# Map stores and local loads on GpSimd's queue, reordered loads, later statistics, and local attention normalised by row sums

## The edit

Four things are done. The stores of the centre, row and column maps move from SyncE's queue to GpSimd's, and the second image's mean, deviation, root and normalisation stand later among the groups. In window attention the first value windows and the one-hots go from ScalarE's queue to SyncE's, behind the first strip. The local attention's loads go from SyncE to GpSimd. In local attention the exponential writes its row sums, the probabilities are multiplied by their reciprocals ahead of the transposes, the product by ones and the reciprocal of its result fall away, and the weighing of the last tile stands before the transposes of this one.

```diff
...
-                    aug = lambda g, h, rows: sc["caug"][g * HPG + h, rows, b * PIX:(b + 1) * PIX]
-                    flat = lambda part: part.rearrange("p s t r c -> p (s t r c)")
-                    wait_all_evacuated(sp, b * NG + c_end)
-                    for g in range(NHG):
-                        for h in range(HPG):
-                            sp.dma_start(aug(g, h, slice(0, HD)), flat(cmap[h * HD:(h + 1) * HD, g, :, :, :, :])).then_inc(c_stored, 16)
-                    for g in range(NHG):
-                        wait_all_evacuated(sp, b * NG + c_end + SROWS * (g + 1))
-                        for h in range(HPG):
-                            sp.dma_start(aug(g, h, slice(HD, HD + WROWS)), flat(rowsc[h * WROWS:(h + 1) * WROWS, g, :, :, :, :])).then_inc(r_stored, 16)
-                    for g in range(NHG):
-                        wait_all_evacuated(sp, b * NG + w_start + WW // XG * (g + 1))
-                        for h in range(HPG):
-                            sp.dma_start(aug(g, h, slice(HD + WROWS, AUG)), flat(colsc[h * WCOLS:(h + 1) * WCOLS, g, :, :, :, :])).then_inc(w_stored, 16)
...
                     nc.gpsimd.memset(naug[AUG // 32 * 32:P, :, :, :], 0.0).then_inc(padded, 1)
+                for b in range(IMGS):
+                    aug = lambda g, h, rows: sc["caug"][g * HPG + h, rows, b * PIX:(b + 1) * PIX]
+                    flat = lambda part: part.rearrange("p s t r c -> p (s t r c)")
+                    wait_all_evacuated(g_, b * NG + c_end)
+                    for g in range(NHG):
+                        for h in range(HPG):
+                            g_.dma_start(aug(g, h, slice(0, HD)), flat(cmap[h * HD:(h + 1) * HD, g, :, :, :, :])).then_inc(c_stored, 16)
+                    for g in range(NHG):
+                        wait_all_evacuated(g_, b * NG + c_end + SROWS * (g + 1))
+                        for h in range(HPG):
+                            g_.dma_start(aug(g, h, slice(HD, HD + WROWS)), flat(rowsc[h * WROWS:(h + 1) * WROWS, g, :, :, :, :])).then_inc(r_stored, 16)
+                    for g in range(NHG):
+                        wait_all_evacuated(g_, b * NG + w_start + WW // XG * (g + 1))
+                        for h in range(HPG):
+                            g_.dma_start(aug(g, h, slice(HD + WROWS, AUG)), flat(colsc[h * WCOLS:(h + 1) * WCOLS, g, :, :, :, :])).then_inc(w_stored, 16)
...
-                            if i == c_start + 1:
+                            if i == c_start + 9:
                                 deviation(b + 1)
-                            if i == c_start + 5:
+                            if i == c_start + 13:
                                 variance(b + 1)
-                            if i == c_start + 7:
+                            if i == c_end + 1:
                                 inverse(b + 1)
-                            if i == c_end + 1:
+                            if i == c_end + 3:
                                 normalise(b + 1, 0)
-                            if i == c_end + 5:
+                            if i == c_end + 7:
                                 normalise(b + 1, 1)
...
-                        if b + 1 < IMGS and i == c_start + 6:
+                        if b + 1 < IMGS and i == c_end:
                             root(b + 1)
...
-                        if b + 1 < IMGS and i == c_start:
+                        if b + 1 < IMGS and i == c_start + 8:
                             group_mean(b + 1)
-                        if b + 1 < IMGS and i == c_start + 4:
+                        if b + 1 < IMGS and i == c_start + 12:
                             group_deviation(b + 1)
...
                 sp.dma_start(ident[:, :], io["ident"]).then_inc(ld_w, 16)
                 load_strip(0)
+                load_values(sp, 0)
                 load_res(0)
+                for m in range(1, NV):
+                    load_values(sp, m)
                 load_strip(1)
+                for g in range(NHG):
+                    load_onehots(nc, io, sp, naug[1], g, ld_h[1])
                 load_res(1)
...
             @block.scalar
             def _(a):
-                for m in range(NV):
-                    load_values(a, m)
-                for g in range(NHG):
-                    a.wait_ge(padded[1][g], 1)
-                    load_onehots(nc, io, a, naug[1], g, ld_h[1])
...
-                sp.dma_start(inputs[4][:, :], io["ident"]).then_inc(l_ld_w, 16)
-                sp.wait_ge(zeroed, 64)
-                for half in range(2):
-                    sp.wait_ge(stored[half], 16 * NSTORE * 2)
-                for c in range(LBUF):
-                    load_local(nc, io, sc, sp, inputs, l_ld, c)
-                body(NI - 1)
+                peeled(sp, NI, body)
...
+                g.wait_ge(l_consts, 3)
+                g.dma_start(inputs[4][:, :], io["ident"]).then_inc(l_ld_w, 16)
+                g.wait_ge(zeroed, 64)
+                for half in range(2):
+                    g.wait_ge(stored[half], 16 * NSTORE * 2)
+                for c in range(LBUF):
+                    load_local(nc, io, sc, g, inputs, l_ld, c)
...
-        rden = sb("lrden", [P, CT, TILE])
+        rowsum = sb("lrowsum", [TILE, 2, LHEADS])
+        rinv = sb("lrinv", [TILE, 2, LHEADS])
...
             def _(sp):
-                for half in range(2):
-                    sp.wait_ge(p_stored[half], 16 * 9 * NI)
                 for c in range(NCHUNK):
                     sp.wait_ge(normed, (c + 1) * TPC)
                     sp.dma_start(chan(sc["lo"])[:, :, c * CHUNK:(c + 1) * CHUNK], o[:, c % 2, :, :]).then_inc(stored[c % 2], 16)
-                    if c + LBUF < NCHUNK:
-                        load_local(nc, io, sc, sp, inputs, ld, c + LBUF)
                 for half in range(2):
                     sp.wait_ge(stored[half], 16 * NI)
+
+            @block.gpsimd
+            def _(g):
+                for half in range(2):
+                    g.wait_ge(p_stored[half], 16 * 9 * NI)
+                for c in range(NCHUNK - LBUF):
+                    g.wait_ge(normed, (c + 1) * TPC)
+                    load_local(nc, io, sc, g, inputs, ld, c + LBUF)
...
                 def transposes(n):
                     tile = n % TPC
-                    ge(t, (expd, (n + 1) * LHEADS),
+                    ge(t, (divided, n + 1),
                        (t_out, n - 1))
...
                     for h in range(LHEADS):
                         at = h % 2 * LHD
-                        for part, w in ((0, val[:, c % LBUF, tile, h * LHD:(h + 1) * LHD]), (1, ones[0:LKEY, :])):
-                            last = nc.tensor.matmul(acc[at:at + LHD, tile % 2, part, h // 2 * TILE:(h // 2 + 1) * TILE], w,
-                                                    probT[:, tile % 2, h, :], start=True, stop=True, tile_position=(0, at))
+                        last = nc.tensor.matmul(acc[at:at + LHD, tile % 2, 0, h // 2 * TILE:(h // 2 + 1) * TILE], val[:, c % LBUF, tile, h * LHD:(h + 1) * LHD],
+                                                probT[:, tile % 2, h, :], start=True, stop=True, tile_position=(0, at))
                     last.then_inc(weighed, 1)
...
                 for n in range(NT):
                     if n + 1 < NT:
                         scores(n + 1)
-                    transposes(n)
                     if n:
                         weigh(n - 1)
+                    transposes(n)
                 weigh(NT - 1)
...
                     for at in range(LHEADS):
                         nc.scalar.activation(prob[:, tile % 2, at, :], sm[:, tile % 2, at // 2, at % 2, :], ACT.Exp,
-                                             bias=bias[:, tile % 2, at:at + 1], scale=SCALE).then_inc(expd, 1)
+                                             bias=bias[:, tile % 2, at:at + 1], scale=SCALE, accum_out=rowsum[:, tile % 2, at:at + 1]).then_inc(expd, 1)
...
                 def finish(n):
                     c, tile = divmod(n, TPC)
                     half = c % 2
-                    ge(v, (weighed, n + 1),
-                       (normed, n))
-                    nc.vector.reciprocal(rden[:, :, :], acc[:, tile % 2, 1, 0:CT * TILE].rearrange("p (c q) -> p c q", c=CT)).then_inc(inverted, 1)
-                    ge(v, (inverted, n + 1))
+                    ge(v, (weighed, n + 1))
                     if tile == 0:
                         ge(v, (stored[half], c // 2 * 16))
-                    nc.vector.tensor_tensor(o[:, half, :, tile * TILE:(tile + 1) * TILE],
-                                            acc[:, tile % 2, 0, 0:CT * TILE].rearrange("p (c q) -> p c q", c=CT),
-                                            rden[:, :, :], ALU.mult).then_inc(normed, 1)
+                    nc.vector.tensor_copy(o[:, half, :, tile * TILE:(tile + 1) * TILE],
+                                          acc[:, tile % 2, 0, 0:CT * TILE].rearrange("p (c q) -> p c q", c=CT)).then_inc(normed, 1)
+
+                def divide(n):
+                    x = n % 2
```

(27 more changed lines are left out.)

## The computation

```python
# group norm, then 7x7 window attention (8 heads of 32), added to the image
k_map, q_map, v_map = (proj(Wk), proj(Wq), proj(Wv))          # 1x1 projections of _gn(x)
logits = einsum('bndl,bndkl->bnkl', kc, patches(q_map) + rel) # rel: row part and column part
x = x + einsum('bnkl,bndkl->bndl', softmax(logits, axis=2), patches(v_map))
# tokens: layer norm, then projections for global and local attention
# local attention: 4 heads of 64, a window of 5 neighbouring tokens
scores = einsum('bshd,bswhd->bshw', q, k_win) / sqrt(hd)
attn = softmax(where(valid, scores, -inf), axis=-1)
o = einsum('bshw,bswhd->bshd', attn, v_win)
# behind it: global attention (8 heads), fusion, feed-forward, top-2 of 8 experts
```

## Where the time went without the edit

| | |
|---|---|
| time, median of 3 runs | 4712.17 us (4705.97 to 4713.87) |
| profiled execution, its own time | 4709.84 us |
| span of the profile | 4707.9 us, mean granted TensorE clock 0.945 |
| busy: TensorE, VectorE, ScalarE, GpSimd | 4177.4, 3100.2, 2461.3, 492.9 us |
| VectorE, reciprocal of 112x4 (window attention) | 178 ns |
| ScalarE, reading a row sum behind an exponential (window attention) | 212 ns |
| SyncE, issuing the first local loads | 1116.25 to 1145.74 us |
| SyncE, issuing the stores of the last two projection chunks | 1145.79 to 1164.18 us |

### Its profile

How to read it: one execution, slowest core, us unless ns; L and a number is a source line. 1 busy time by engine, 2 the same in 40 slices (tenths; PEclk the granted TensorE clock), 3 DMA queues, 4 the chain that set the end, 5 groups by cost and what they waited for, 6 DMA issues and landing times. The chain is left out here.

```text
span 4707.9 us, 92392 instructions
## 1 busy us (share of the span) xinstructions
PE 4177.4 (89%) x31712; PEld 2404.4 (51%) x31712; DVE 3100.2 (66%) x5586; ACT 2461.3 (52%) x4172; POOL 492.9 (10%) x398
## 2 busy tenths in 40 slices
PE   6759899897769999999999999999996888865995
PEld 4536666565634444444444444455552444434994
DVE  3237677664977777777777777777772677764333
ACT  1116566454425555555555555555553566654662
POOL 1000000000000000000000000000001466632331
PEclk9979999898979999999999999999997999987996
DMA  3444444266450020200202020110003222215336
GB/s 131 130 114 96 96 105 104 96 209 213 144 127 30 31 59 32 59 31 33 59 32 59 31 59 31 44 47 31 32 31 101 77 89 92 78 46 154 118 91 196
DMA packets 290183, 392.81 MB, mean 83 GB/s; under 512 B 84755, under 2 KB 264783, under 8 KB 280946
## 3 DMA queue, kind: packets, MB, share of 16 engines
q1 hardware_dynamic: 264554, 290.09, 23.1%
q10 hardware_dynamic: 13480, 69.22, 3.6%
q0 software_dynamic: 11776, 28.14, 1.7%
HBM read 193.42 MB, written 193.85 MB: 82 GB/s over the span
## 5 line engine op out<-in xcount | busy, mean ns | idle before, releaser
L1546 ACT ACTIVATE kprob<-kscore 128x896 f32<-128x896 f32 x1400 | 1278.2, 917 | 948.2 <-PE kscore L1500 948.2
L1576 DVE TENSOR_REDUCE kpart<-kmps 128x1 f32<-128x448 f32 x2744 | 1581.1, 621 | 254.6 <-PE kmps L1484 248.3
L1510 PE MATMUL kacc<-kprob,kvs 128*64 128x448 f32 x5600 | 1305.7, 543 | 10.0 <-ACT kprob L1546 10.0
L1484 PE MATMUL kmps<-kks,kqs 96*64 96x448 f16 x5488 | 927.4, 359 | 27.2 <-DMA kvs<-scratch_gv 25.9
L1500 PE MATMUL kscore<-kqs,kks 97*64 97x448 f16 x5600 | 775.4, 354 | 14.8 <-DMA kqs<-kmt 7.8
L1484 PEld LDWEIGHTS kmps<-kks,kqs 96*64 96x64 f16 x5488 | 323.3, 109 | 499.9 <-DVE kpart L1576 213.4
L1500 PEld LDWEIGHTS kscore<-kqs,kks 97*64 97x64 f16 x5600 | 328.9, 110 | 452.0 <-issue 321.0
L1510 PEld LDWEIGHTS kacc<-kprob,kvs 128*64 128x64 f32 x5600 | 384.9, 137 | 236.0 <-ACT kprob L1546 103.3
L674 PE MATMUL hscore<-hnaug,hcaug 128*112 128x280 f32 x896 | 250.7, 424 | 64.3 <-DMA hcaug<-scratch_caug 23.6
L1594 DVE COPY kaccs<-kacc 128x448 f32<-128x448 f32 x56 | 35.0, 625 | 304.9 <-PE kacc L1510 304.9
L619 ACT COPY hprobT<-htps 100x448 f32<-100x448 f32 x224 | 117.7, 533 | 206.6 <-PE htps L689 205.4
(11 more groups left out here) (267 smaller groups left out, 5137.3 us busy)
## 6 DMA issues: line engine op xcount, KB each, us to landing
scratch_xrows<-kfill ACTq DMA_DIRECT2D x56, 1040.0 KB, 3.9
ext<-scratch_xrows SPq DMA_DIRECT2D x56, 260.0 KB, 3.0
hcaug<-scratch_caug SPq DMA_DIRECT2D x28, 462.0 KB
cy<-scratch_yrows SPq DMA_DIRECT2D x28, 448.0 KB, 11.8
hnaug<-scratch_nmap SPq DMA_DIRECT2D x28, 434.0 KB
hvwin<-scratch_vmap SPq DMA_DIRECT2D x104, 100.0 KB
kqs<-scratch_gq SPq DMA_DIRECT2D x48, 196.0 KB, 5.9
kks<-scratch_gk SPq DMA_DIRECT2D x24, 392.0 KB, 7.5
```

What stands on the lines that cost most here:

```text
L1484: last = nc.tensor.matmul(mps[h * QT:(h + 1) * QT, m % NMB, 0:CHUNK], qs[target][0:SPLIT, chunk, h, j * QT:(j + 1) * QT], ks[target][0:SPL ...
L1510: ins = nc.tensor.matmul(acc[at:at + 2 * HD, 0:CHUNK], vs[s][:, kt, h, :, :].rearrange("p a d -> p (a d)"), prob[:, kt % NPB, h, :], start ...
L1546: nc.scalar.activation(prob[:, kt % NPB, :, :], score[:, kt % 2, :, 0:CHUNK], ACT.Exp, scale=float(HD) ** -0.5).then_inc(expd, 1)
L1576: nc.vector.tensor_reduce(part[:, j, kc:kc + 1], mps[:, m % NMB, 0:CHUNK], AX.X, ALU.max).then_inc(reduced, 1)
```

## On the chip

The kernel now needs 0.60% more time.

The changed kernel took 4738.24 us (median of 4 runs, 4735.40 to 4741.31) against 4709.86 us of the kernel before beside it: a ratio of 1.0060, with a 95% interval of 1.0043 to 1.0078. It is slower by 28 us. The profiled execution took 4739.3 us, with a span of 4737.4 us.

The account below looks back on a forecast made before the run. Engines run the stages one after another, so savings and losses reach the end; the TensorE-VectorE loop sets local attention. A 38 us loss against 35 us gains gave +3 us, 4713 us, range 4686 to 4738 us.

Parts of the forecast that it names:

- The loop: Local attention: scaling after the next tile's maxima, transposes after scaling, later scores behind them; 4.0 us instead of 3.32 us.
- The price of a tile: Local attention: 1.42 us maxima, about 0.83 us reciprocal and multiply, 0.60 us transposes, 1.1 us scores, plus signals: 4.0 us.
- the term of 38 us: Local attention: 56 tiles, each losing 0.68 us, about 38 us lost.
- the strongest way to end slower: Local attention: TensorE, idle nearly half the loop, gets a lower clock; tile 4.5 us, kernel about 4741 us; slower 0.33.
- the likeliest case: Whole kernel: no change that can be told, at 4713 us; chance of within 0.2% 0.36.
- The gains: Ahead of local attention: savings in maps, window attention and the idle time after projections, together 35 us.
- Maps: Map stage: about 10 us less waiting for queued stores, about 4 us from statistics held later.
- Window attention: Window attention: first strip comes 23.6 us late; with values and one-hots behind it, 7 us saved.
- The turn from the projections to local attention: Before local attention: TensorE idles 23.2 us, last chunks' stores standing behind local loads; some 14 us should go.

## Looking back

### Why the prediction was wrong

The prediction set a loss of 38 us in local attention (56 tiles, each longer by 0.68 us) against gains of 35 us ahead of it and came to no change at 4713 us. The kernel came out 28 us slower.

The main cause is a loop that the new normalisation makes in local attention, and the lower clock that TensorE is granted in it. The stage went from 197 to 260 us. With the old normalisation put back alone, the changed kernel took 4669.3 instead of 4738.2 us; with the new normalisation alone, the kernel before took 4780.4 instead of 4711.5 us. Both are 69 us.

**The loop: right.** The prediction said that the scaling behind the next tile's maxima, and the transposes behind the scaling, close a loop through TensorE and VectorE. With the scores issued two tiles ahead of the transposes, the same instructions took 165 us instead of 260 us in the stage, and the kernel 4640 us. Without the loop the new normalisation does save time: the stage of the kernel before took 197 us.

**The price of a tile: the step that failed.** The prediction took 4.0 us for each tile, from durations of the kernel before at its clock of 0.94. At full clock the loop is even a little shorter: a tile granted 1.00 took 3.82 us. But the stage was granted 0.62 on the mean, between the levels of 1.2 and 2.4 GHz; a tile measured at 0.68 took 4.91 us, the mean tile 4.64 us (260 us over 56 tiles), and the term of 38 us measured 62.7 us. The prediction named exactly this as the strongest way to end slower (4.5 us a tile, 4741 us) and yet kept the old clock for the likeliest case. That 4741 us lies so near to the measured 4738 us is partly luck: the stage lost 62.7 us, about what such a tile gives, but the gains were 9 us larger than put, and 10.6 us came on top behind the stage. In the new loop TensorE's work in a tile is smaller by the product by ones, and each tile has a pause of 1.4 to 1.9 us before the transposes, where the kernel before had 0.8 us. With that pause filled by products that nothing reads (0.8 to 0.9 us left), the clock was 0.98, the stage 219.5 us and the kernel 4702 us: some 40 of the 63 us are the clock, some 22 us the loop itself. The Trainium skill, "TensorE: Matmul & The Clock Gate", section "HAM oscillation — how this bites in real kernels", tells of short groups of matmuls that each wait for a DMA and find the lower clock behind the wait; here the waits were for VectorE's scaling and shorter than those of its example, 1.4 to 1.9 us, and the trace agrees in the effect, with 0.62 in this stage.

**The gains: near in sum, not in their places.** Together they were put at 35 us and measured 43.7 us in the trace; all of the change but the normalisation makes the kernel 42 us faster. That the sum came near is partly luck, as misses of both signs offset each other.

- Maps, put at 14 us (10 us of a wait for stores, 4 us for the later statistics), gave 20.3 us. The wait of 18.7 us for stores went fully. Of the 13.3 us wait for the mean, 7.4 us came back as waits for the evacuation of the value maps. And 6.5 us were lost at the end: with the stores on GpSimd's queue, the next stage began 11.9 instead of 5.3 us behind TensorE's last product, a term that the sum does not have.
- Window attention, put at 7 us for an earlier first strip, gave 20.4 us. The first strip did come sooner, by 8.7 us from the start of the stage. What the sum left out is larger: ScalarE had spent the first 43 us of the stage on issuing DMAs; without them its first exponential came 12.6 us instead of 44.2 us into the stage, and TensorE's wait for the exponentials fell from 22.9 to 0.7 us. The one-hots, moved to the end of the queue, then made the second strip wait for 10.6 us.
- The turn from the projections to local attention, put at 14 us, gave 3.0 us. The idle time ahead of it did shrink, by 16.6 us, but the local loads, issued early, stretched one projection chunk from 17 to 31.3 us. With the same loads held back until the last input chunks of the projections were in, that chunk took 17.7 us, but 13 us of the idle time came back, and the kernel was no faster. The prediction took the place in SyncE's queue for the cost; most of it was the traffic of 4.8 MB. The Trainium skill, "DMA: Bandwidth & Descriptors", section "Issuing engines are not separate DMA queues", says that DMAs of all issuing engines interleave on the same 16 DMA engines; these two runs agree, with about 14 and 13 us lost though the loads had left SyncE's queue.

**What stays open.** The code behind local attention is not touched, and the profile after shows 10.6 us more for it (3356.4 against 3345.8 us). It lies between 3349 and 3358 us in the profiles of the changed kernel and of the five variants, with the old and the new normalisation alike, and the one profile of the kernel before is the lowest. What sets it was not found.

### What to carry to other kernels

When a step moves from behind a product to ahead of it, write down each engine's order of instructions and look for a circle through two engines; if there is one, issue the producer one more tile ahead before counting what the step saves. Price a stage that will leave TensorE pausing in each tile at the lower clock too, and let that case share the weight of the likeliest one. Moving a transfer to another queue takes away issue time from the engine that issued it, which can be large if that engine computes, but the bytes still collide wherever they land.

### What was not expected of the hardware

- More work on TensorE made a stage faster: with 896 products more in it, which nothing reads, the local attention stage fell from 260 to 219.5 us, since the granted clock rose from 0.62 to 0.98.
- Twenty DMA issues at the start of window attention kept ScalarE for 42.8 us, 2.1 us each.
- From the end of GpSimd's last DMA issue in the map stage to the next stage 8.8 us passed (8.76 to 8.80 us in the five traces with these stores on GpSimd); with SyncE storing the maps it was 0.7 us (two traces). No engine shows an instruction in that time, and what it is was not tested.
